# An expert phase with its slots reordered and its VectorE steps in pairs of tiles, and smaller moves in the phases beside it

### What does this kernel compute?

```python
x = x + L0_attn(layernorm(x))     # 16 heads of 16, full, with a bucketed bias by distance

def L0_ffn(x, gate_w, lb_bias, w1, w2, cfc, cproj):       # E = 8 experts, K = 2
    logits = einsum('btd,ed->bte', x, gate_w)
    _, idx = top_k(logits + lb_bias, K)
    w = sigmoid(take_along_axis(logits, idx, axis=-1))
    w = w / (sum(w, axis=-1, keepdims=True) + 1e-06)
    we = einsum('nke,nk->ne', one_hot(idx, E), w)
    hidden = square(relu(einsum('nd,ehd->neh', x, w1)))
    moe_out = einsum('ned,ne->nd', einsum('neh,edh->ned', hidden, w2), we)
    shared = einsum('bth,dh->btd', square(relu(einsum('btd,hd->bth', x, cfc))), cproj)
    return moe_out + shared

x = x + L0_ffn(layernorm(x))
x = x + L1_attn(layernorm(x))     # 16 query and 4 value heads, window of 64 tokens, rope
x = x + L1_ffn(layernorm(x))      # fp4 quantised, silu(gate) * up
```

### What was edited?

phase_qkv: GpSimd writes the bias lines to memory in eight parts, one before its work on each chunk, once all of x has been loaded; before, it wrote them in two stores ahead of that work. phase_experts: the order of the work in a slot changes on TensorE, ScalarE and VectorE; VectorE takes two tiles a step where it normalises, adds the projection and adds the shared block; the four running sums of the expert counts become one reduction and one sum, with more matmuls in the ranking; the load of chunk 1 waits for the first turned tile and the load of the expert weights for the fourth. In the part with the experts' tiles VectorE adds two gathered tiles a step; the ring of gathered tiles grows from 8 to 16; the shared blocks of the last three chunks write to another PSUM tensor than the hidden layer, and VectorE adds each chunk's gathered rows right behind its shared block. phase_local: TensorE no longer computes the shifted value rows with a second group of four matmuls; a DMA copies them within SBUF. The memset of d_xT goes with it.

```diff
-            for cls in range(2):
-                pool.dma_start(k.LS[:, cls], line[:, cls * D:(cls + 1) * D].unsqueeze(1).to_broadcast([NH, P, D])).then_inc(k.s_lstored, 16)
+            def store_lines(c):
+                cls, rows = c // CPB, P // CPB
+                pool.dma_start(k.LS[:, cls, c % CPB * rows:(c % CPB + 1) * rows],
+                               line[:, cls * D:(cls + 1) * D].unsqueeze(1).to_broadcast([NH, rows, D])).then_inc(k.s_lstored, 16)
+
             pool.dma_start(k.BC.rearrange("g c j -> (g c j)").unsqueeze(0), far[0:1].rearrange("p g c j -> p (g c j)")).then_inc(k.s_lstored, 16)
 
+            pool.wait_ge(s_x[2], START + 16 * (NC - 2))
             for c in range(NC):
+                store_lines(c)
                 for i in range(TILES):
                     n, m = divmod(i, KD)
                     j = c * TILES + i
...
-    XRING, YRING, GRING, HRING = 6, 4, 8, 4
+    XRING, YRING, GRING, HRING = 6, 4, 16, 4
...
             sp.dma_start(tri[:, :], k.tri_d).then_inc(s_w2, 16)
+            sp.wait_ge(s_ot, START + 1)
             load(1)
+            sp.wait_ge(s_ot, START + TPC)
             sp.dma_start(w1_sb[:, :, :, :].rearrange("p k e h -> p k (e h)"), w1.rearrange("(k p) n -> p k n", p=P)).then_inc(s_wx, 16)
             sp.dma_start(w2_sb[:, :, :, :].rearrange("p k e h -> p k (e h)"), w2.rearrange("(k p) n -> p k n", p=P)).then_inc(s_wx, 16)
...
-                act.wait_ge(s_lg, START + c + 1)
+                act.wait_ge(s_z, START + c + 1)
                 act.wait_ge(s_gd, count(c * GATE))
-                act.activation(sg[:, :, :], lg[:, :, :], ACT.Sigmoid).then_inc(s_sg, 1)
+                act.activation(sg[:, :, :], ps_g[:, 0, 0:TPC * NE].rearrange("p (t e) -> p t e", e=NE), ACT.Sigmoid).then_inc(s_sg, 1)
...
 
             for s in range(NC + 2):
+                if 0 <= s - 2 < KEPT:
+                    squares(s - 2, 0)
                 if 0 <= s - 1 < NC:
                     copy_x(s - 1)
                 if 0 <= s - 2 < KEPT:
-                    squares(s - 2, 0)
                     squares(s - 2, 1)
                 if s < NC:
...
             def attention_out(c):
                 st = lns[c]
                 dve.wait_ge(s_attt, START + c)
-                for t in range(TPC):
-                    dve.wait_ge(s_ot, START + c * TPC + t + 1)
-                    heads = ps_a[:, t % 2].rearrange("p (h e) -> p h e", e=VW)
-                    st.mark(dve.reciprocal(rec[:, t], heads[:, :, HD]))
+                for i in range(PAIRS):
+                    dve.wait_ge(s_ot, START + c * TPC + 2 * i + 2)
+                    heads = ps_a[:, :, :].rearrange("p t (h e) -> p (t h) e", e=VW)
+                    scale = rec[:, 2 * i:2 * i + 2].rearrange("p t h -> p (t h)")
+                    st.mark(dve.reciprocal(scale, heads[:, :, HD]))
                     st.wait()
-                    dve.tensor_tensor(att[:, t].rearrange("p (h e) -> p h e", e=HD), heads[:, :, 0:HD],
-                                      rec[:, t].unsqueeze(2).to_broadcast([P, NH, HD]), ALU.mult).then_inc(s_att, 1)
+                    dve.tensor_tensor(att[:, 2 * i:2 * i + 2].rearrange("p t (h e) -> p (t h) e", e=HD), heads[:, :, 0:HD],
+                                      scale.unsqueeze(2).to_broadcast([P, 2 * NH, HD]), ALU.mult).then_inc(s_att, 1)
...
             def add(c):
                 dve.wait_ge(s_bias, START + c + 1)
-                for t in range(TPC):
-                    dve.wait_ge(s_pj, START + c * TPC + t + 1)
-                    dve.tensor_tensor(k.x_all[:, c, t], ps_a[:, t % 2, 0:D], k.x_all[:, c, t], ALU.add).then_inc(s_x1, 1)
-                dve.wait_ge(s_x1, START + c * TPC + TPC)
+                for i in range(PAIRS):
+                    x = k.x_all[:, c, 2 * i:2 * i + 2].rearrange("p t d -> p (t d)")
+                    dve.wait_ge(s_pj, START + c * PAIRS + i + 1)
+                    dve.tensor_tensor(x, ps_a[:, i], x, ALU.add).then_inc(s_x1, 1)
+                dve.wait_ge(s_x1, START + (c + 1) * PAIRS)
...
             def choose(c):
                 st = gates[c]
                 dve.wait_ge(s_gate, START + c + 1)
-                dve.wait_ge(s_sg, START + c)
-                dve.tensor_copy(lg[:, :, :], ps_g[:, 0, 0:TPC * NE].rearrange("p (t e) -> p t e", e=NE)).then_inc(s_lg, 1)
-                dve.wait_ge(s_lg, START + c + 1)
-                st.mark(dve.tensor_tensor(z[:, :, :], lg[:, :, :], lb_sb[:, :].unsqueeze(1).to_broadcast([P, TPC, NE]), ALU.add))
-                st.wait()
+                dve.tensor_tensor(z[:, :, :], ps_g[:, 0, 0:TPC * NE].rearrange("p (t e) -> p t e", e=NE),
+                                  lb_sb[:, :].unsqueeze(1).to_broadcast([P, TPC, NE]), ALU.add).then_inc(s_z, 1)
+                dve.wait_ge(s_z, START + c + 1)
...
-                st.mark(dve.tensor_tensor(mask[:, :, :], oh[:, c, 0], oh[:, c, 1], ALU.add))
-                for t in range(TPC):
-                    st.wait()
-                    ins = dve.tensor_tensor(cum[:, place(c) + t + 1], cum[:, place(c) + t], mask[:, t], ALU.add)
-                    st.mark(ins)
+                dve.tensor_tensor(mask[:, :, :], oh[:, c, 0], oh[:, c, 1], ALU.add).then_inc(s_mask, 1)
+                dve.wait_ge(s_mask, START + c + 1)
+                st.mark(dve.tensor_reduce(new[:, :], mask[:, :, :].rearrange("p t e -> p e t"), AX.X, ALU.add))
                 st.wait()
-                dve.memset(small[:, :], 0.0).then_inc(s_mask, 1)
+                dve.tensor_tensor(cum[:, before(c) + 1], cum[:, before(c)], new[:, :], ALU.add).then_inc(s_cum, 1)
+                dve.wait_ge(s_cum, START + c + 1)
...
-            def accumulate(c):
-                dve.wait_ge(s_x1, START + (c + 1) * TPC)
-                for t in range(TPC):
-                    dve.wait_ge(s_out, START + c * TPC + t + 1)
-                    dve.tensor_tensor(k.x_all[:, c, t], ps_h[:, t % 2, 0:D], k.x_all[:, c, t], ALU.add).then_inc(s_acc, 1)
+            def accumulate(c, ps):
+                dve.wait_ge(s_x1, START + (c + 1) * PAIRS)
+                for i in range(PAIRS):
+                    x = k.x_all[:, c, 2 * i:2 * i + 2].rearrange("p t d -> p (t d)")
+                    dve.wait_ge(s_out, START + c * PAIRS + i + 1)
+                    dve.tensor_tensor(x, ps[:, i], x, ALU.add).then_inc(s_acc, 1)
...
                 c, i, t = gathers[m]
-                dve.wait_ge(s_acc, START + min(c + 1, KEPT if m < NG0 else NC) * TPC)
+                dve.wait_ge(s_acc, START + (c + 1) * PAIRS)
...
                     attention_out(s)
                 if 0 <= s - 1 < NC:
                     choose(s - 1)
-                if 0 <= s - 2 < KEPT:
-                    accumulate(s - 2)
                 if s < NC:
                     add(s)
                     statistics(s)
...
                     scales(s)
                 if 0 <= s - 1 < NC:
                     rows(s - 1)
+                if 0 <= s - 2 < KEPT:
+                    accumulate(s - 2, ps_h)
+                if 0 <= s - 1 < NC:
                     if s == BATCHES[batch(s - 1)][1]:
                         tile_list(batch(s - 1))
             done = 0
...
                     copy_he(n - 2)
                 if tile(n - 3):
                     copy_ye(n - 3)
-                if n >= TILES[0] + LAST + 4 and done < NG0:
-                    combine(done)
-                    done += 1
-            for m in range(done, NG0):
-                combine(m)
+                for _ in range(2):
+                    if n >= TILES[0] + LAST + 4 and done < NG0:
+                        combine(done)
+                        done += 1
             for c in range(KEPT, NC):
-                accumulate(c)
-            for m in range(NG0, len(gathers)):
-                combine(m)
+                accumulate(c, ps_a)
+                for m, (cm, i, t) in enumerate(gathers):
+                    if cm == c:
+                        combine(m)
...
-            def turn_sums(c):
-                pe.wait_ge(s_ld[c % 2], START + (c // 2 + 1) * 32)
-                for t in range(TPC):
-                    if t < 2:
-                        pe.wait_ge(s_x1, count(c * TPC - 1 + t))
-                    else:
-                        pe.wait_ge(s_att, START + c * TPC + t - 1)
+            def turn_sums(c, i):
+                if i == 0:
+                    pe.wait_ge(s_ld[c % 2], START + (c // 2 + 1) * 32)
+                    pe.wait_ge(s_x1, START + c * PAIRS)
+                else:
+                    pe.wait_ge(s_att, START + c * PAIRS + i)
+                for t in (2 * i, 2 * i + 1):
                     for g in range(NG):
                         last = pe.transpose(ps_a[:, t % 2, g * P:(g + 1) * P], o_sb[:, c % 2, g, t * P:(t + 1) * P], ident[:, :])
                     last.then_inc(s_ot, 1)
...
             def project(c):
                 pe.wait_ge(s_aT, START + KD * (c + 1))
                 for t in range(TPC):
-                    if t >= 2:
```

(114 more changed lines are left out.)

### What does the profiler show before the change?

The page is one execution under the profiler, slowest core; times in us unless marked ns, Lnnn a source line. Parts: engine busy times, 40 slices in busy tenths (PEclk is TensorE's granted clock), DMA queues, the critical chain, the costliest instruction groups (busy, mean ns, idle before and its releaser), DMA issues. The chain is left out here.

```text
span 2803.5 us, 40645 instructions
## 1 busy us (share of the span) xinstructions
PE 2358.9 (84%) x13616; PEld 1058.5 (38%) x13616; DVE 2145.4 (77%) x3975; ACT 1472.7 (53%) x2026; POOL 888.8 (32%) x900
## 2 busy tenths in 40 slices
PE   4826999999999999999999957689944777768898
PEld 2511222222222222222222246567722455446665
DVE  3948999999999999999999735533433666578986
ACT  2403777777777777777777824334412545432221
POOL 2831123131321323113331224430343434323333
PEclk8956999999999999999999979789976888889999
DMA  8384123141232314123010153133520000000000
GB/s 165 120 130 79 32 47 61 34 75 32 56 52 54 55 31 70 38 62 61 18 32 23 44 205 111 67 118 97 157 77 19 1 1 1 1 36 14 14 14 17
DMA packets 127449, 162.51 MB, mean 58 GB/s; under 512 B 22704, under 2 KB 105008, under 8 KB 126480
## 3 DMA queue, kind: packets, MB, share of 16 engines
q1 hardware_dynamic: 118768, 135.53, 19.8%
q0 software_dynamic: 8096, 23.34, 3.4%
q10 hardware_dynamic: 384, 1.05, 0.3%
HBM read 106.57 MB, written 52.49 MB: 57 GB/s over the span
## 5 line engine op out<-in xcount | busy, mean ns | idle before, releaser
L609 DVE TENSOR_REDUCE b_max<-b_ps_m 128x1 f32<-128x512 f32 x2048 | 1319.5, 686 | 63.4 <-PE b_ps_m L655 53.6
L585 ACT ACTIVATE b_p<-b_ps_s 128x1024 f32<-128x1024 f32 x1024 | 992.5, 1021 | 359.8 <-PE b_ps_s L676 359.6
L689 PE MATMUL b_ps_o<-b_p,v_all 128*17 128x512 f32 x4096 | 539.8, 599 | 7.4 <-POOL b_p L552 7.4
L676 PE MATMUL b_ps_s<-b_q,b_k 99*128 99x512 bf16 (+3 forms) x2432 | 536.4, 349 | 0.8 <-ACT b_p L585 0.2
L655 PE MATMUL b_ps_m<-b_mk,b_mq 64*128 64x512 bf16 x2048 | 410.3, 396 | 100.9 <-DVE b_max L609 67.7
L552 POOL TENSOR_TENSOR b_p<-b_p,b_e 128x512 f32<-128x512 f32 (+1 forms) x304 | 320.0, 1069 | 515.6 <-ACT b_p L585 503.4
L655 PEld LDWEIGHTS b_ps_m<-b_mk,b_mq 64*128 64x128 bf16 x2048 | 101.5, 93 | 724.7 <-DVE b_max L609 659.1
L676 PEld LDWEIGHTS b_ps_s<-b_q,b_k 99*128 99x128 bf16 x2432 | 187.3, 98 | 248.0 <-ACT b_p L585 113.5
L528 POOL TENSOR_TENSOR b_shift<-b_far,b_max 128x16 f32<-128x16 f32 x64 | 12.5, 215 | 543.9 <-DVE b_max L603 543.7
L951 POOL DMA_INDIRECT c_gt<-expert_outs,c_out_pos x64 | 61.3, 958 | 183.5 <-DMA expert_outs<-c_ye 116.8
L689 PEld LDWEIGHTS b_ps_o<-b_p,v_all 128*17 128x17 f32 x4096 | 67.8, 95 | 128.7 <-issue 102.7
(11 more groups left out here) (276 smaller groups left out, 2973.0 us busy)
## 6 DMA issues: line engine op xcount, KB each, us to landing
b_q<-qk_parts SPq DMA_DIRECT2D x384, 64.0 KB
qk_parts<-a_parts SPq DMA_DIRECT2D x32, 384.0 KB, 2.9
b_k<-qk_parts SPq DMA_DIRECT2D x48, 256.0 KB, 9.5
c_xg<-expert_rows SPq DMA_DIRECT2D x78, 128.0 KB, 2.1
expert_outs<-c_ye SPq DMA_DIRECT2D x78, 128.0 KB, 1.7
b_mk<-qk_parts SPq DMA_DIRECT2D x64, 128.0 KB, 4.8
attention_out<-b_o SPq DMA_DIRECT2D x32, 256.0 KB, 2.6
c_o<-attention_out SPq DMA_DIRECT2D x8, 1024.0 KB, 6.0
```

Of the source, the lines that this page charges most:

```text
L585: act.activation(pp[:, n % RING], ps_s[:, pi], ACT.Exp).then_inc(s_exp, 1)
L609: dve.tensor_reduce(mx4[:, u % 2, row, kc:kc + 1], ps_m[:, slot_of(n) % MAXBUF], AX.X, ALU.max).then_inc(s_red, 1)
L676: last = pe.matmul(ps_s[:, pi, h, lo:hi], kk[:, g % 2, 2 * pi + h, kt * P:(kt + 1) * P], qq[:, u % 2, side, 2 * pi + h, lo:hi], start=True ...
L689: last = pe.matmul(ps_o[VW * j:VW * j + VR, :], k.v_all[:, g // NG * KT + kt, g % NG * HG + j], pp[:, (2 * t + j // 2) % RING, j % 2], sta ...
```

### What were the times without the change?

| what | value |
|---|---|
| median of 3 runs | 2803.56 us (2802.51 to 2804.67) |
| the profiled execution: its own time | 2805.34 us |
| its span | 2803.5 us |
| mean granted TensorE clock | 0.921 |
| TensorE, VectorE, ScalarE, GpSimd busy | 84%, 77%, 53%, 32% |

### What happened to the run time?

| | before | after |
|---|---|---|
| median of 4 runs | 2804.11 us (2802.51 to 2806.94) | 2708.50 us (2703.84 to 2714.88) |
| the profiled execution: its own time | 2805.34 us | 2706.01 us |
| its span | 2803.5 us | 2704.2 us |
| mean granted TensorE clock | 0.921 | 0.935 |

A forecast was written before the change was run, and what follows sets the result against it. The prediction took waits in four stretches to bound the gain, with the long attention unchanged: 18 + 28 + 23 + 15 = 84 us, of which 80 were kept, so 2724 us, range 2700 to 2752 us.

The forecast's parts named there:

- these same four stretches: Layer 0's projections 18 us, slots of the experts 28, end of the experts 23, local attention 15: 84 us off.
- Layer 0's projections: phase_qkv: VectorE stands 31.57 us until x lands behind the bias-line stores; removing this takes 18 us off.
- x first: In layer 0's projections, x loaded ahead of the bias-line stores lets chunk 2 start near 43 us.
- The slots: phase_experts: TensorE fills waits with the shared block, its own work of about 19 us sets the pace; 28 us off.
- the running sums: Expert counts in each slot: their 2.82 us lie on the ring from one chunk's statistics to the next.
- the ring with 2.82 us: Expert slots: the loop from one chunk's statistics to the next, 24.33 us, with the running sums taking 2.82 us of it.
- The end of the experts: GpSimd stands 18.65 us between gathers, held by a ring of 8; 24 unhindered gathers end near 2077: 23 us off.
- Local attention: phase_local: 2 us of memsets, 5 us for eight tiles ahead, 8 us for 24 more: 15 us off.
- The other side: Projections and slots fail, only gathers and local attention gain: about 2812 us; slower by over 0.2% given 0.03.
- The danger named: Layer 0's projections: x lands no earlier while GpSimd starts its chunks 40 us late; part of the 2812 us case.
- The other half: Expert slots: shared output behind the ranking makes each slot 3 us longer instead of 5 shorter; part of the 2812 us case.
- the 4 us kept back for new waits: Whole kernel: of the 84 us summed, 80 were kept, against small new waits.

### Why was the prediction right, and where its reasons failed?

The main cause of the 95.6 us is that three standstills were taken out. About 30 us came from layer 0's projections, where two stores of 2048 KB had kept the DMA engines to themselves; 32 us from the slots of the experts, where TensorE had stood 4.0 us a slot for VectorE and had run at a lower granted clock; and 23 us from the end of the experts, where gathers had waited for additions and TensorE for VectorE. Some 16 us came from local attention. The forecast was 2724 us with a range of 2700 to 2752; 2708.5 us lie inside, 15.5 us below the forecast. It added up savings in these same four stretches, 84 us, of which it kept 80; they measured 101.2 us in the two profiles. Two of the four were sized to 1.4 us, one of them by luck. The reasons were wrong in three places.

**Layer 0's projections, 18 us said, 30 measured: the mis-sized term.** The argument was that x landed late, at 63.20 us, behind the stores of the bias lines, and that with x first chunk 2 would start near 43 us, at some cost for GpSimd waiting for x and issuing eight stores. It started at 31.43 us. But "x first" is not what shortened the stretch: with the stores whole but behind x, x had landed by 23.07 us and chunk 2 started at 31.17 us, and the stretch still took 159.91 us, against 162.10 before and 132.05 after. ScalarE then stood 33.4 us for a store of q and k parts. The step that failed is that x was taken for the only transfer that the bias lines held up. The cause of the gain is that they are written in parts, one ahead of each chunk: eight parts without any wait for x gave 131.68 us. A part of 512 KB lands in 8.7 us, less than the 12.98 us of a chunk, and ScalarE no longer waits for the stores behind it; behind two whole stores, the second of which lands 47.8 us after its issue, it does. Size and spacing of the parts were not tried apart. The Trainium skill's page "DMA: Bandwidth & Descriptors", section "Issuing engines are not separate DMA queues", says that transfers started by different engines run on the same 16 DMA engines and interleave. The trace agrees that GpSimd's stores delay SyncE's, with the DMA engines fully busy from 40 to 60 us. How little a small store gains from interleaving shows here alone: with the bias lines whole, stores of 384 KB issued from 27.9 to 36.8 us landed at 61.5 to 74.7 us, around the landing of the second large store at 72.0 us.

**The slots, 28 us said, 32 measured: right mechanism, one wrong step.** The forecast was that TensorE would fill its waits with the shared block and that its own work would set the pace at about 19 us a slot. It does, at 17.11 us in the middle slots. With the old order put back and everything else kept, the stretch took 216.23 us against 180.58 after and 212.64 before: without the order the whole gain is lost. The wait that it fills is TensorE's 4.0 us a slot for VectorE's division of the attention's sums. The mis-sized term is TensorE's own work, 19 us said and 17.0 measured. It is busy 18.3 to 19.2 us in the middle slots of the kernel before, with that standstill and at a granted clock of 0.86 to 0.93; without it the clock was 1.00 and the work took 17.01 us. So the four slots without the list of tiles gave 5.7 to 8.1 us each, not 5; the one with it gave 2.6 us, and the start and the other slots some 2 us instead of 3.

The wrong step was the running sums. They were put on the ring with 2.82 us, read from one slot. In five of eight slots of the kernel before the four sums take 0.77 us, and about 2.8 to 3.1 us in the three where GpSimd's addition of the bias, 2.35 us, ran at the same time. In each of the three one sum ended within 0.04 us of that addition. Under the old order shortening them did nothing. Put back under the new order they made three middle slots 1.7 to 2.0 us longer, and the stretch 7.7 us, of which some is chance. Not their own 0.35 us did it: two of them met GpSimd's addition again, TensorE then stood 2.1 us for VectorE, whose chain had become nearly as long as its own, and its granted clock fell to 0.91 in the third slot.

**The end of the experts, 23 us said, 22.7 measured: right size by luck, cause half right.** The forecast blamed the 18.65 us between gathers on the ring of 8 tiles and saw 24 gathers go 1.26 us apart once it was larger. The gathers do, but a ring of 8 put back alone left the end as it was (44.30 us against 45.29). With the additions also put behind the last shared blocks a gap of 14.93 us returned and the end took 58.72 us. The step that failed is that the ring was taken for the cause: what kept it full is that VectorE's first addition came behind the third shared block. Either cure helps, the ring by some 10 us as an estimate if the additions stay late, but with the additions early it is worth nothing. The order of the additions gives 13 to 14 us of the 22.7. The other 9.3 us are no term of the forecast: TensorE's matmuls for the three shared blocks took 34.7 us before and 25.7 us after, because TensorE stood 4.68 us for VectorE and the granted clock was 0.85 instead of 1.00. That both together come to the 23 us said is luck.

**Local attention, 15 us said, 16.4 measured.** The terms were 2 us of memsets, 5 us for the eight tiles ahead and 8 us in the loop. In the traces the first projection starts 2.0 us earlier in the phase; from there to the first scores it takes 31.1 us instead of 34.3, so 3.2 us; from the first to the last scores 259.5 us instead of 270.8, so 11.3 us. ScalarE waited 57.7 us in total for the projection instead of 73.8, which fits the forecast's mechanism. No run took this part apart, so that the second group of matmuls is the cause is argued from the rows and not shown. The phase took 325.5 to 332.2 us in the other kernels that hold the same code here.

**The other side.** The danger named, worth about 2812 us, was that x would not land earlier and that GpSimd would start 40 us late; neither came. GpSimd waited 10.87 us for x and began its first chunk at 24.12 us, against 23.01 before; without that wait the stretch was 0.4 us shorter. The other half was that the shared output behind the ranking would make each slot 3 us longer; the middle slots became 5.7 to 8.1 us shorter. Of the 4 us kept back for new waits nothing was found in the stretches that the change touches.

### What carries over to other kernels?

Where a wait ends with a transfer's landing, look at what else the DMA engines carry in that time. The large stores here held up whatever was behind them, and moving one transfer to the front only moved the wait to the next; parts that land within one step of the loop took it away. A full ring is a question about its consumer: find what frees the buffers, and when, before adding buffers. Taking the standstill out of TensorE's slots gave more than the standstill, because its granted clock rose with it: compare the busy time too. And read the duration of a short operation in several slots, with what the other engines do at that moment, before it goes into a sum; a cost off the critical path today can lie on it once the engine next to it has been made faster.

### What did the runs show of the hardware?

A sum of 128x8 values on VectorE, 166 to 168 ns as a rule, took up to 2489 ns in the kernel before. The row of that line from the query for its tile (durations in ns, min/median/max):

```profile
L1105 DVE TENSOR_TENSOR c_cum<-c_cum,c_mask x32: 166/168/2489, 1661.1 to 1828.7; 128x8 f32<-128x8 f32 x32
```

The long ones lie beside GpSimd's addition of 128x1024 values (2.35 us). There are three of them in the kernel before and two in the kernel with the four sums put back, and each ended with that addition to within 0.04 us. The page "SBUF — State Buffer" of the Trainium skill, section "Who interferes with whom", says that the port pair which the two engines share is an exclusive lock, so that the one that comes later blocks until the other is done. The trace agrees: it is a block for the rest of GpSimd's operation, not a slowdown. A single-input operation was caught too, `c_var_eps` of 128x4 values, 0.17 us as a rule and 1.82 us beside the same addition in the kernel after.

The bias lines, 4 MB written from one SBUF line per head, moved with the DMA engines fully busy at 116 to 123 GB/s from 21 to 55 us of the kernel before, other transfers included, while the loads ahead of them had gone at up to 362 GB/s. Bytes alone did not tell how long the engines were taken.
